# Summing both ternary weights' magnitudes when they land, in an attention and feed-forward block on eight cores

## The chip, the cores and the metric

The kernel runs on all 8 cores of one Trainium2 chip. Each core computes one batch entry of 1024 tokens by itself, with its own copies of the weights, and the cores exchange nothing. The metric is the device time in microseconds of the slowest core. Engines: PE is TensorE (PEld its weight loads), DVE VectorE, ACT ScalarE, POOL GpSimd, SP the engine that issues every transfer of this kernel.

## What is computed

All inputs are float32; x is (8, 1024, 256), the attention weight W (768, 256), W1 (1024, 256), W2 (256, 1024).

```python
# attention, one head; the softmax runs over axis 1, the queries
qkv = einsum('bsd,fd->bsf', x, W) + b
q, k, v = split(qkv, 3)
attn = softmax(einsum('bik,bjk->bij', q, k) / 256, axis=1)
x = layernorm(x + einsum('bij,bjk->bik', attn, v))
# feed-forward with ternary weights
def ternary(w):
    scale = max(mean(abs(w)), 1e-8)          # one number for the whole matrix
    return clip(round(w / scale), -1, 1)
h = gelu(einsum('bsd,fd->bsf', x, ternary(W1)) + b1)      # exact gelu
x = layernorm(x + einsum('bsf,df->bsd', h, ternary(W2)) + b2)
```

Each ternary weight needs the mean magnitude of all its 262,144 elements before any element can be rounded. An element becomes its sign where its magnitude is over half the scale, and 0 elsewhere.

## The kernel before

A float32 operand is split in a high and a low part of the type float32r, and PE multiplies high by low, low by high and high by high. The program of each engine is written out by hand, in order, and the engines meet at semaphores; what stands later in an engine's list waits for what stands earlier.

**Stages.** The key weight and the query weight are multiplied into one matrix M, and `g` is x times M, computed in four units: units 0 and 1 for the first 512 tokens (`first_g`), 2 and 3 for the second 512 (`g_unit`). The scores of tile j (128 keys, j = 0 to 7, against 1024 queries) are 12 matmuls of 512 columns on PE, in one of three pairs of PSUM banks (`scores(j)`). For each tile DVE takes the row maximum (`row_max`, L704) and makes the bias (`exp_bias`, L712), ACT takes the exponential (L517) and rounds it to its high part p_hi (L522), and DVE subtracts for the low part p_lo (`p_low`, L720). `values(j)` on PE gives v of tile j, DVE takes it out of PSUM (`take_values`, L670), ACT scales it by the reciprocal of the sum (`v_high`, L526), and POOL makes its low part in two passes (`v_low`: v_scaled, L884, and v_hl, L888). Then PE multiplies p by v: `first_mixes` does four output tiles side by side, first their keys of tiles 0 to 4, then of tile 5, 6 and 7, and for output tile 0 it waits for p_lo and the low part of v of each key tile. After that come four more output tiles, layer norms, transposes, and the feed-forward part (`ups`, `down`), which need the ternary weights.

**PSUM banks.** `values(5)` writes bank 7, which holds unit 2 of g until DVE has made g_lo of it, so PE waits for `g_low(2)` (L676) there. `g_unit(3)` waits for `take_values(4)`, and `scores(4)` and `values(6)` for `g_low(3)`. `scores(j)` waits for the exponential of tile j - 3. The first mix waits for `take_values(7)`.

**The order on PE** here is `scores(0)`, `scores(1)`, `values(4)`, `g_unit(2)`, `scores(2)`, `g_unit(3)`, `values(5)`, `scores(3)`, `scores(4)`, `values(6)`, `scores(5)`, `values(7)`, `scores(6)`, `total_w2`, `scores(7)`, `first_mixes`.

**The ternary weights.** SP issues the load of W1 (L202), then of W2 (L203), 1 MB each, into `tern_raw`. For each weight ACT makes `abs_w` in four parts with a running sum of each (`sums`, L503) and the signs in one pass over 2048 columns (`sign`, L496). DVE adds the four sums (`abs_sums`, L681). The total over the 128 partitions comes for W1 from a partition all-reduce on POOL (L916), for W2 from a matmul with ones on PE (`total_w2`). DVE makes scale and cut of it (`thresholds`, L689 and L692) and then four passes per weight (`ternary`, L699), each comparing 512 columns of `abs_w` with the cut and multiplying by the sign. PE needs them only at `up(0)`.

**The place of that work before.** ACT does the sums and the sign of W1 ahead of the exponential of tile 0, the sign of W2 behind it, and one part of W2's sums behind each of the exponentials of tiles 1 to 4. DVE makes W1's parts 0, 1 and 2 in tiles 0, 1 and 2, W2's sum in tile 5 and its cut in tile 6. POOL does its two all-reduces (one for the attention bias, one for W1) and then `v_low(0)` to `v_low(7)`.

## Time and profile before

| what | us |
|---|---|
| time, median of 2 runs (102.44 and 103.24) | 102.84 |
| time of the profiled execution | 102.59 |
| span of its slowest core, core 1 | 100.8 |
| spans of its eight cores | 99.8 to 100.8 |
| PE busy | 94.5 (94%) |
| DVE busy | 77.1 (76%) |
| ACT busy | 60.8 (60%) |
| POOL busy | 34.9 (35%) |
| granted clock of PE, all cores | 0.995 to 1.0 |

The page of the profile is of the slowest core; the trace holds all eight. A span runs from a core's first instruction to its last, and the profiled execution's own time is 1.8 us above the largest span. Busy shares are means over the whole span, so a share says little of a stage: what a stage is worth is read from who waits for whom in it.

### The profile page before, as it was taken

How to read it: one execution, taken by the hardware profiler on the slowest of the kernel's cores; microseconds unless marked ns; L12 is line 12 of the kernel's file. 1: busy time of each engine (PE TensorE's matmuls, PEld its weight loads, DVE VectorE, ACT ScalarE, POOL GpSimd, SP SyncE). 2: the span in 40 equal slices, each digit the busy share in tenths (PEclk: the TensorE clock that was granted, in tenths of full speed). 3: DMA queues.
4: the chain of work that ended last, by engine and by line, in shares of the span. 5: the costliest groups of instructions: out<-in, count | busy, mean ns of one | idle time of the engine just before them, and what ended most of it. 6: DMA issues, size and time to landing. Idle time of an engine off the chain costs nothing.

```text
span 100.8 us, 1609 instructions; the slowest of 8 cores (99.8 to 100.8 us)
## 1 busy us (share of the span) xinstructions
PE 94.5 (94%) x547; PEld 83.2 (83%) x547; DVE 77.1 (76%) x167; ACT 60.8 (60%) x103; POOL 34.9 (35%) x68
## 2 busy tenths in 40 slices
PE   5996999999999999999999999999999999999930
PEld 5885998888888888888888888888888988899920
DVE  1136496896999999998949979779979768685770
ACT  5034739999994999679400426348998466852030
POOL 0000100100584534355702835962391250304250
PEclk9999999999999999999999999999999999999999
DMA  2989999930000000000000000000000002000123
GB/s 40 224 208 306 338 335 246 277 142 0 0 3 0 0 0 3 7 0 0 0 0 0 0 0 7 3 0 0 0 0 0 0 0 74 37 3 37 67 104 104
DMA packets 2456, 6.46 MB, mean 64 GB/s; under 512 B 272, under 2 KB 784, under 8 KB 2192
## 3 DMA queue, kind: packets, MB, share of 16 engines
q1 hardware_dynamic: 2448, 6.36, 21.3%
q8 instruction: 4, 0.07, 0.3%
q14 instruction: 4, 0.03, 0.1%
HBM read 5.31 MB, written 1.05 MB: 63 GB/s over the span
## 4 chain that ended last, share of the span: by engine, by line
PE 84%; DMA 7%; SPq 1%; DVE 1%; ACT 1%; POOL 1%; issue 1%; POOLq 1%; DVEq 0%; ACTq 0%
PE psum L222 59%; PE psum L373 13%; DMA p_f<-in_x_t 7%; PE psum L372 6%; PE psum L369 2%; PE psum L395 2%; PE psum L370 1%; SPq L196 1%; PE psum L287 1%; ACT xt_hi L482 1%; POOLq L42 1%; POOL rstd L898 1%; PE psum L292 0%; DVE stats L747 0%; DVE x L739 0%
## 5 line engine op out<-in xcount | busy, mean ns | idle before, releaser
L373 PE MATMUL psum<-v_hl,p_hi 128*128 128x512 f32 x56 | 20.0, 395 | 0.0
L532 ACT ACTIVATE x<-x,shift,rstd 128x256 f32<-128x256 f32 x11 | 6.6, 600 | 19.5 <-POOL shift L902 19.3
L372 PE MATMUL psum<-v_hl,p_lo 128*128 128x256 f32 x56 | 15.7, 280 | 0.0
L549 ACT ACTIVATE p_f<-psum,column 128x512 f32<-128x512 f32 x16 | 10.7, 687 | 3.3 <-PE psum L222 3.3
L222 PE MATMUL psum<-xt_hi,g_lo 128*128 128x512 f32 x32 | 12.6, 393 | 0.0
L222 PE MATMUL psum<-xt_hi,g_hi 128*128 128x512 f32 x32 | 12.5, 391 | 0.0
L222 PE MATMUL psum<-xt_lo,g_hi 128*128 128x512 f32 x32 | 12.5, 390 | 0.0
L373 PEld LDWEIGHTS psum<-v_hl,p_hi 128*128 128x128 f32 x56 | 10.5, 188 | 2.1
L720 DVE TENSOR_TENSOR p_lo<-p_f,p_hi 128x1024 fp32r<-128x1024 f32 x8 | 11.2, 1394 | 0.5 <-ACT p_hi L522 0.5
L898 POOL TENSOR_TENSOR rstd<-mean_var,neg_half 128x1 f32<-128x1 f32 x16 | 9.9, 617 | 3.7 <-DVE mean_var L751 3.7
L372 PEld LDWEIGHTS psum<-v_hl,p_lo 128*128 128x128 f32 x56 | 10.5, 188 | 0.4
L517 ACT ACTIVATE p_f<-psum,s_bias 128x1024 f32<-128x1024 f32 x8 | 8.9, 1114 | 2.9 <-DVE s_bias L712 2.8
L888 POOL TENSOR_TENSOR v_hl<-v_scaled,v_hl 128x256 fp32r<-128x256 f32 x8 | 7.8, 978 | 7.5 <-ACT v_hl L526 7.1
L704 DVE TENSOR_REDUCE s_max<-psum 128x1 f32<-128x1024 f32 x8 | 9.7, 1214 | 0.8 <-PE psum L222 0.8
L222 PE MATMUL psum<-x1t_lo,w 128*128 128x512 f32 x32 | 10.1, 398 | 0.0
L222 PE MATMUL psum<-x1t_hi,w 128*128 128x512 f32 x32 | 10.1, 395 | 0.0
L896 POOL TENSOR_TENSOR neg_mean<-zero,mean_var 128x1 f32<-128x1 f32 x11 | 2.4, 221 | 19.3 <-DVE mean_var L751 19.3
L884 POOL TENSOR_TENSOR v_scaled<-v_f,p_rsum 128x256 f32<-128x256 f32 x8 | 5.7, 716 | 9.8 <-issue 7.1
L522 ACT ACTIVATE p_hi<-p_f 128x1024 fp32r<-128x1024 f32 x8 | 8.4, 1053 | 0.0
L739 DVE TENSOR_TENSOR x<-psum,x 128x256 f32<-128x256 f32 x15 | 6.3, 423 | 2.6 <-PE psum L222 2.4
L222 PE MATMUL psum<-w,h_lo 128*128 128x256 f32 x32 | 7.7, 280 | 0.0
L222 PE MATMUL psum<-w,h_hi 128*128 128x256 f32 x32 | 7.7, 279 | 0.0
(106 smaller groups left out, 222.6 us busy)
## 6 DMA issues: line engine op xcount, KB each, us to landing
tern_raw<-in_w_t SPq DMA_DIRECT2D x2, 1024.0 KB, 12.0
x<-in_x SPq DMA_DIRECT2D x2, 512.0 KB, 15.7
out<-x SPq DMA_DIRECT2D x3, 256.0 KB, 2.4
wqk<-in_w_qk SPq DMA_DIRECT2D x2, 257.0 KB, 3.2
p_f<-in_x_t SPq DMA_DIRECT2D x2, 256.0 KB, 5.9
p_f<-in_x_t SPq DMA_DIRECT2D x1, 512.0 KB, 7.7
wv_raw<-in_w_v SPq DMA_DIRECT2D x1, 256.0 KB, 7.0
out<-x SPq DMA_DIRECT2D x2, 128.0 KB, 2.0
```

The costliest lines, as they stand in the source:

```text
L222: last = nc.tensor.matmul(dst, lhs, rhs, start=start and n == 0, stop=stop and n == len(terms) - 1)
L372: nc.tensor.matmul(*low, start=False, stop=False)
L373: last = nc.tensor.matmul(*high, start=False, stop=j == TILES - 1)
L517: nc.scalar.activation(p_f[:, j % 2, :], ps_scores(j), ACT.Exp, bias=s_bias[:, j:j + 1], accum_out=p_sum[:, j:j + 1]).then_inc(exp_done, 1)
L522: nc.scalar.activation(p_hi[:, j, :], p_f[:, j % 2, :], ACT.Copy).then_inc(p_hi_set, 1)
L532: nc.scalar.activation(x1[:, i, :], x1[:, i, :], ACT.Identity, bias=shift[:, k:k + 1], scale=rstd[:, k:k + 1]).then_inc(normed_act, 1)
L549: nc.scalar.activation(h_f[:, u % RH, :], ps_h[u], ACT.Gelu, bias=b1_col[:, u % FC:u % FC + 1]).then_inc(gelu_done, 1)
L704: nc.vector.tensor_reduce(s_max[:, j:j + 1], ps_scores(j).rearrange("p a n -> p (a n)"), AX_X, ALU.max, negate=True).then_inc(max_set, 1)
L720: nc.vector.tensor_tensor(p_lo[:, j, :], p_f[:, j % 2, :], p_hi[:, j, :].bitcast(F32), ALU.subtract).then_inc(p_lo_set, 1)
L739: nc.vector.tensor_tensor(x1[:, i, :], ps_acc[k][:, 0:D], x1[:, i, :], ALU.add).then_inc(acc_free, 1)
L888: nc.gpsimd.tensor_tensor(v_hl[:, j, 1, :], v_scaled[:], v_hl[:, j, 0, :].bitcast(F32), ALU.subtract).then_inc(v_lo_set, 1)
L898: nc.gpsimd.tensor_tensor(rstd[:, k:k + 1], mean_var[:, k, 1:2], neg_half[:], ALU.pow).then_inc(rstd_set, 1)
```

## The change

ACT now makes the magnitudes and sums of both weights ahead of the exponential of tile 0, then the signs of W1 behind the high part of tile 0 and the signs of W2 behind that of tile 2. Both totals over the partitions are made by POOL (`totals`), the second once DVE has added W2's four sums in tile 1, and both ahead of `v_low(0)`. The matmul `total_w2`, its buffer in PSUM, its semaphore and a memset on DVE are gone. DVE makes W1's cut in tile 1, W2's in tile 2, and W1's ternary parts 0, 1, 2 in tiles 2, 3, 4; part 3 and all of W2's parts stand where they stood.

```diff
@@ -452,7 +442,7 @@
             scores(4)
             values(6); scores(5)
             values(7); scores(6)
-            total_w2(); scores(7)
+            scores(7)
             first_mixes()
...
-            def total_w2():
-
-                pe.wait_ge(abs_summed, W2 + 1)
-                pe.wait_ge(v_taken, TILES - 1)
-                products(ps_sums, [(ones[:], part_sum[:, W2, :])]).then_inc(abs_psum, 1)
-
             def mix_part(i, js):
...
-                    elif i == 2:
-
-                        pe.wait_ge(scale_set, W2 + 1)
                     elif i < 4:
...
@@ -582,8 +572,8 @@
             g_high(0)
             g_high(1)
-            sums(W1, range(PARTS))
-            sign(W1)
+            for n in (W1, W2):
+                sums(n, range(PARTS))
             for j in range(TILES):
                 exponentials(j)
                 if j == 1:
@@ -591,10 +581,8 @@
                 if j:
                     v_high(j - 1)
                 p_high(j)
-                if j == 0:
-                    sign(W2)
-                elif j <= PARTS:
-                    sums(W2, [j - 1])
+                if j in (0, 2):
+                    sign([W1, None, W2][j])
                 if j == 1:
                     g_high(DC + 1)
...
             def thresholds(n):
 
-                if n == W1:
-                    dve.wait_ge(total_set, 1)
-                else:
-                    dve.wait_ge(abs_psum, 1)
-                nc.vector.tensor_scalar(scale[:, n:n + 1], [total[:, 0:1], ps_sums[:, 0:1]][n], 1.0 / (D * FF), MIN_SCALE,
+                dve.wait_ge(total_set, n + 1)
+                nc.vector.tensor_scalar(scale[:, n:n + 1], total[:, n:n + 1], 1.0 / (D * FF), MIN_SCALE,
                                         ALU.mult, ALU.max).then_inc(scale_set, 1)
...
@@ -813,26 +797,22 @@
                 row_max(j)
                 if j:
                     softmax_sums(j - 1)
-                else:
-                    abs_sums(W1)
                 exp_bias(j)
-                if j == 0:
-                    thresholds(W1)
-                    ternary(W1, 0)
-                if j == 5:
-                    abs_sums(W2)
+                if j < 2:
+                    abs_sums(j)
                 if j:
                     p_low(j - 1)
-                if j == 6:
-                    thresholds(W2)
                 if j == 1:
+                    thresholds(W1)
                     take_values(4)
-                    ternary(W1, 1)
                     g_low(2)
                 if j == 2:
                     g_low(3)
                     take_values(5)
-                    ternary(W1, 2)
+                    thresholds(W2)
+                    ternary(W1, 0)
+                if j in (3, 4):
+                    ternary(W1, j - 2)
                 if j in (4, 5):
                     take_values(j + 2)
...
+            def totals(n):
+                pool.wait_ge(abs_summed, n + 1)
+                nc.gpsimd.partition_all_reduce(total[:, n:n + 1], part_sum[:, n:n + 1], P,
+                                               bass.bass_isa.ReduceOp.add).then_inc(total_set, 1)
+
             pool.wait_ge(bqk_set, 2)
             nc.gpsimd.partition_all_reduce(dot_total[:], dot_sum[:], P, bass.bass_isa.ReduceOp.add).then_inc(dot_summed, 1)
-            pool.wait_ge(abs_summed, 1)
-            nc.gpsimd.partition_all_reduce(total[:, 0:1], part_sum[:, W1, 0:1], P,
-                                           bass.bass_isa.ReduceOp.add).then_inc(total_set, 1)
+            totals(W1)
+            totals(W2)
             pool.wait_ge(const_set, CONSTS)
             for j in range(TILES):
                 v_low(j)
```

Left out of the diff: the one-column `part_sum`, the constant CONSTS (7, now 6), `abs_sums` writing that column, and the names of the buffer and semaphore that are gone.

On ACT, from the unit g_high(1) of the first half to the exponential of tile 1 (p_f), before:

```order
L510 ACTIVATE g_hi<-psum,g_bias 128x512 [waits g_psum,bias_set] x2
L503 ACTIVATE abs_w,abs_part<-tern_raw 128x512 [waits w1_loaded]
L503 ACTIVATE abs_w,abs_part<-tern_raw 128x512 x3
L496 ACTIVATE w<-tern_raw 128x2048 [waits w1_loaded]
L517 ACTIVATE p_f,p_sum<-psum,s_bias 128x1024 [waits bias_ready]
L522 ACTIVATE p_hi<-p_f 128x1024 [waits exp_done]
L496 ACTIVATE w<-tern_raw 128x2048 [waits w2_loaded]
L517 ACTIVATE p_f,p_sum<-psum,s_bias 128x1024 [waits bias_ready]
```

and with the change:

```order
L500 ACTIVATE g_hi<-psum,g_bias 128x512 [waits g_psum,bias_set] x2
L493 ACTIVATE abs_w,abs_part<-tern_raw 128x512 [waits w1_loaded]
L493 ACTIVATE abs_w,abs_part<-tern_raw 128x512 x3
L493 ACTIVATE abs_w,abs_part<-tern_raw 128x512 [waits w2_loaded]
L493 ACTIVATE abs_w,abs_part<-tern_raw 128x512 x3
L507 ACTIVATE p_f,p_sum<-psum,s_bias 128x1024 [waits bias_ready]
L512 ACTIVATE p_hi<-p_f 128x1024 [waits exp_done]
L486 ACTIVATE w<-tern_raw 128x2048 [waits w1_loaded]
L507 ACTIVATE p_f,p_sum<-psum,s_bias 128x1024 [waits bias_ready]
```

The four passes over W2, with their wait for its load, now stand ahead of the first exponential, and the sign pass between the first two exponentials is W1's.

On DVE, from the low part of tile 1 (p_lo, in tile 2's turn) on to tile 3, before:

```order
L720 TENSOR_TENSOR p_lo<-p_f,p_hi 128x1024 [waits p_hi_set]
L676 SCALAR_TENSOR_TENSOR g_lo<-psum,g_bias,g_hi 128x512 [waits g_hi_set]
L670 TENSOR_TENSOR v_f<-psum,v_bias 128x258 [waits v_psum]
L699 SCALAR_TENSOR_TENSOR w<-abs_w,cut,w 128x512 [waits sign_set,cut_set]
L704 TENSOR_REDUCE s_max<-psum 128x1 [waits s_psum]
L716 RECIPROCAL p_rsum<-p_sum 128x1 [waits exp_done]
L712 TENSOR_SCALAR s_bias<-s_max,v_f 128x1 [waits max_set,v_taken]
L720 TENSOR_TENSOR p_lo<-p_f,p_hi 128x1024 [waits p_hi_set]
```

and with the change:

```order
L704 TENSOR_TENSOR p_lo<-p_f,p_hi 128x1024 [waits p_hi_set]
L663 SCALAR_TENSOR_TENSOR g_lo<-psum,g_bias,g_hi 128x512 [waits g_hi_set]
L657 TENSOR_TENSOR v_f<-psum,v_bias 128x258 [waits v_psum]
L673 TENSOR_SCALAR scale<-total 128x1 [waits total_set]
L676 TENSOR_SCALAR cut<-scale 128x1 [waits scale_set]
L683 SCALAR_TENSOR_TENSOR w<-abs_w,cut,w 128x512 [waits sign_set,cut_set]
L688 TENSOR_REDUCE s_max<-psum 128x1 [waits s_psum]
L700 RECIPROCAL p_rsum<-p_sum 128x1 [waits exp_done]
L696 TENSOR_SCALAR s_bias<-s_max,v_f 128x1 [waits max_set,v_taken]
L704 TENSOR_TENSOR p_lo<-p_f,p_hi 128x1024 [waits p_hi_set]
L683 SCALAR_TENSOR_TENSOR w<-abs_w,cut,w 128x512 [waits sign_set,cut_set]
L688 TENSOR_REDUCE s_max<-psum 128x1 [waits s_psum]
```

W2's scale and cut have come in ahead of tile 2's ternary pass, and a ternary pass ahead of the row maximum of tile 4; one more stands in tile 4.

On POOL, from the first all-reduce to the low part of tile 0 (ISA rows without names load code), before:

```order
L914 ISA
L914 ISA dot_total<-dot_sum 128x1 [waits bqk_set]
L916 ISA total<-part_sum 128x1 [waits abs_summed]
L884 ISA
L884 TENSOR_TENSOR v_scaled<-v_f,p_rsum 128x256 [waits rsum_set,const_set]
L888 TENSOR_TENSOR v_hl<-v_scaled,v_hl 128x256 [waits v_scaled_set,v_hi_set]
```

and with the change:

```order
L899 ISA
L899 ISA dot_total<-dot_sum 128x1 [waits bqk_set]
L895 ISA total<-part_sum 128x1 [waits abs_summed] x2
L864 ISA
L864 TENSOR_TENSOR v_scaled<-v_f,p_rsum 128x256 [waits rsum_set,const_set]
L868 TENSOR_TENSOR v_hl<-v_scaled,v_hl 128x256 [waits v_scaled_set,v_hi_set]
```

A second all-reduce for the weights, which waits for the second of DVE's sums, now stands ahead of the code load and of `v_low(0)`.

## Rows read from the trace of the kernel before

**Rows 1.** Page, parts 1 and 2: busy us and share; busy tenths in 40 slices.

```profile
PE 94.5 (94%) x547; PEld 83.2 (83%) x547; DVE 77.1 (76%) x167; ACT 60.8 (60%) x103; POOL 34.9 (35%) x68
...
PE   5996999999999999999999999999999999999930
```

**Rows 2.** Cores view: span and granted clock of each core.

```profile
core 1: 100.8 us, clock 1.000
...
core 6: 100.4 us, clock 0.998
```

**Rows 3.** Chain of waits, core 1: start us, us, what.

```profile
10.75 31.69 PE psum L222 x166
```

**Rows 4.** Timeline of PE, core 1: start us, us, instruction, [idle before <-releaser].

```profile
39.31 0.28 PE L222 MATMUL psum<-part_sum,ones 128*128 128x2 f32 x2
39.45 0.48 PE L222 MATMUL psum<-xt_hi,g_lo 128*128 128x512 f32 x1
39.76 0.40 PE L222 MATMUL psum<-xt_lo,g_hi 128*128 128x512 f32 x1
...
42.28 0.39 PE L369 MATMUL psum<-v_hl,p_hi 128*128 128x512 f32 x1
...
52.03 0.27 PE L372 MATMUL psum<-v_hl,p_lo 128*128 128x256 f32 x1
```

**Rows 5.** Source view of the load of W2, core 6: issue; landing.

```profile
L203 SPq DMA_DIRECT2D tern_raw<-in_w_t x1: 710/710/710, 4.9 to 4.9; - x1
...
DMA to landing us min/median/max: 13.2/13.2/13.2
```

**Rows 6.** Timeline of ACT, core 6.

```profile
14.48 0.64 ACT L503 ACTIVATE abs_w<-tern_raw 128x512 f32<-128x512 f32 x1 [1.94 <-DMA tern_raw<-in_w_t]
...
16.95 1.90 ACT L496 ACTIVATE w<-tern_raw 128x2048 fp32r<-128x2048 f32 x1
18.76 1.09 ACT L517 ACTIVATE p_f<-psum,s_bias 128x1024 f32<-128x1024 f32 x1
...
23.82 0.68 ACT L510 ACTIVATE g_hi<-psum,g_bias 128x512 fp32r<-128x512 f32 x1
```

**Rows 7.** Timelines of DVE and PE, core 6.

```profile
24.54 0.75 DVE L676 SCALAR_TENSOR_TENSOR g_lo<-psum,g_bias,g_hi 128x512 fp32r<-128x512 f32 x1 [0.98 <-ACT g_hi L510]
...
25.75 0.41 PE L222 MATMUL psum<-wv_hi,xt_hi 128*128 128x258 f32 x2
```

**Rows 8.** Timelines of DVE and PE, core 7.

```profile
24.65 0.75 DVE L676 SCALAR_TENSOR_TENSOR g_lo<-psum,g_bias,g_hi 128x512 fp32r<-128x512 f32 x1 [1.19 <-ACT g_hi L510]
...
25.55 0.48 PE L222 MATMUL psum<-wv_hi,xt_hi 128*128 128x258 f32 x2 [0.21 <-DVE g_lo L676]
```

**Rows 9.** Timeline of DVE, core 1.

```profile
19.58 0.75 DVE L699 SCALAR_TENSOR_TENSOR w<-abs_w,cut,w 128x512 fp32r<-128x512 f32 x1
...
29.15 1.00 DVE L699 SCALAR_TENSOR_TENSOR w<-abs_w,cut,w 128x512 fp32r<-128x512 f32 x1
...
39.34 0.41 DVE L670 TENSOR_TENSOR v_f<-psum,v_bias 128x258 f32<-128x258 f32 x1
...
42.65 0.14 DVE L689 TENSOR_SCALAR scale<-psum 128x1 f32<-128x1 f32 x1
...
42.90 1.22 DVE L704 TENSOR_REDUCE s_max<-psum 128x1 f32<-128x1024 f32 x1
```

**Rows 10.** Timeline of POOL, core 1.

```profile
26.26 0.60 POOL L884 TENSOR_TENSOR v_scaled<-v_f,p_rsum 128x256 f32<-128x256 f32 x1 [7.09 <-issue]
...
33.45 0.74 POOL L888 TENSOR_TENSOR v_hl<-v_scaled,v_hl 128x256 fp32r<-128x256 f32 x1 [1.40 <-ACT v_hl L526]
...
44.26 0.61 POOL L884 TENSOR_TENSOR v_scaled<-v_f,p_rsum 128x256 f32<-128x256 f32 x1 [0.48 <-DVE p_rsum L716]
...
47.42 1.45 POOL L884 TENSOR_TENSOR v_scaled<-v_f,p_rsum 128x256 f32<-128x256 f32 x1
49.01 1.00 POOL L888 TENSOR_TENSOR v_hl<-v_scaled,v_hl 128x256 fp32r<-128x256 f32 x1
```

More of the change, by code:

```diff
@@ L65, in postln_block_kernel @@
         PART = D * FF // P // PARTS
-        abs_part, part_sum = sb("abs_part", [P, 2, PARTS]), sb("part_sum", [P, 2, 2])
+        abs_part, part_sum = sb("abs_part", [P, 2, PARTS]), sb("part_sum", [P, 2])
         dot_sum = sb("dot_sum", [P, 1])
@@ L636, in setup @@
                 nc.vector.memset(zero[:], 0.0).then_inc(const_set, 1)
-                nc.vector.memset(part_sum[:], 0.0).then_inc(const_set, 1)
                 nc.vector.memset(v_bias[:, D + 1:DV], 0.0).then_inc(const_set, 1)
```

7 lines of the change are left out of this document (3 added, 4 removed).

## The prediction

> **What bounds the kernel now.** I read the page first, then the cores, the chain, and then the timelines of one engine at a time around the change. PE is busy for 94.5 of 100.8 us and in nearly every slice [rows 1]. The chain of waits says the same more sharply: from 10.75 us on it is one unbroken run of matmuls, the first piece alone 31.69 us long [rows 3], and it leaves PE only at 94.8 us, for the last norm. So work on ACT, DVE and POOL costs nothing as long as it arrives before PE asks, and moving it earlier can give nothing back: PE waits for none of it on core 1. The cores lie close together (core 1 at 100.8 us, core 6 at 100.4) [rows 2], and the slowest decides, so a wait must be looked for on each of them. One such wait exists already: on core 7 `values(5)` starts 0.21 us late because DVE's g_lo of unit 2 is late, 0.90 us after that g_lo started (24.65 to 25.55) [rows 8]. This is the spot that the change touches.
>
> **The matmul that goes.** `total_w2` starts at 39.31 and the scores behind it at 39.45 and 39.76 [rows 4]. From 39.76 to 42.28 there are eleven steps of 0.23 us. Two steps take 0.45 us where one is needed, so PE saves **0.22 us**. Its waits, and that of output tile 2 for W2's scale, cost nothing now, since PE doesn't stop there. The memset that goes lies at the start of DVE, where DVE waits for a load afterwards: nothing.
>
> **The first wait that comes.** ACT must now have W2 before the first exponential. Core 6 is the worst case: the load is issued at 4.9 us and lands 13.2 us later, at 18.1 [rows 5]. W1's four parts take from 14.48 to 16.95, 2.47 us [rows 6]. W2's four parts are equal in form and then run from 18.1 to 20.6, so the exponential of tile 0 starts at 20.6 instead of 18.76 [rows 6], 1.8 us late. Of these, 1.1 us are a pure wait for the load, and the rest is a sign pass of 1.90 us replaced by sums of 2.47 us. Behind that exponential ACT's list is equally long up to g_hi of unit 2, since W1's sign pass stands where W2's stood, both over 2048 columns. Nothing gives the 1.8 us back there: before, DVE idled 0.98 us for that g_hi [rows 7]. So g_hi moves from 23.82 to 25.6, g_lo from 24.54 to 26.35, and `values(5)` can start 0.90 us after that, at 27.25, as core 7 measured it [rows 8]. PE is there at 25.75 [rows 7]: it stands for **1.5 us** on core 6. Taken over the other cores the bounds are 0.6 us (if W2 has landed when W1's parts are done, only 0.6 us of the delay remain, and core 7 shows a core with no slack at all) and 1.5 us. I take 1.5, because the slowest core counts and core 6 is only 0.4 us shorter than core 1. Behind `values(5)`, `g_low(3)` comes in the same distance from `g_low(2)` as before, so `scores(4)` finds it just ready; no second charge. `take_values(4)` gets W1's thresholds ahead of it and follows a p_low that is also late, which may move a part of this wait forward to `g_unit(3)`, but it is the same wait.
>
> **The second wait, on DVE's list.** From tile 2 on DVE has more to do than before. W2's thresholds cost 0.25 us (42.65 to 42.90) [rows 9] in tile 2 instead of tile 6, which evens out by tile 7. Two ternary passes of W1 have moved from tiles 0 and 1, where they lay in idle time, into tiles 3 and 4. A pass takes 0.75 us alone and 1.00 where POOL works beside it (19.58, 29.15) [rows 9]. Two such passes and some collisions of the p_low passes make 1.3 to 1.9 us; I take 1.5, in the lower half, because only the tiles in which POOL catches up are in question. DVE's lag at tile 7 is then 1.8 + 1.5 = 3.3 us on core 6, and ACT and POOL follow DVE from tile to tile: v_scaled already waits for DVE's p_rsum [rows 10]. Who feels it? The first mix needs `take_values(7)`, done at 39.75 (39.34 + 0.41) [rows 9] for a PE that comes at 42.28 [rows 4]: 2.5 us of slack. PE itself is 1.5 - 0.2 = 1.3 us late, so the slack shrinks by 2.0: covered, but barely. The matmuls of key tile 7 read v_hl of tile 7, done at 50.01 (49.01 + 1.00) [rows 10], at 52.03 [rows 4]: 2.0 us of slack, which shrinks by 2.0. So this wait is just about to open, and its bounds are 0 (collisions as before) and 0.5 us (with 1.9 instead of 1.5, and a ternary pass beside it). I take **0.3 us**.
>
> What sets this term is how DVE and POOL share. v_scaled takes 0.61 us alone and 1.45 for tile 7, where DVE's p_low runs beside it; v_hl takes 0.74 alone and 1.00 there [rows 10]. The work is the same, so one waits for the other. By these rows the term is 0.3; with the durations of undisturbed passes v_hl of tile 7 would be done 1.1 us earlier and the term would be 0, 103.7 us in all. The Trainium skill (SBUF — State Buffer, Who interferes with whom) states for a DVE instruction with two SBUF inputs against a GpSimd one that reads SBUF that whoever issues first holds the shared interface for the whole instruction and the other blocks fully. By that rule, the trace agrees, and each ternary pass newly placed in tiles 2 to 4 can lose a whole POOL pass, which is the upper end, 104.2 us.
>
> **POOL.** Its second all-reduce waits for W2's sums (tile 1 on DVE, behind the reciprocal that needs the first exponential, so near 22 us), and only then the code load follows, visible as 7.09 us of "issue" before v_scaled of tile 0 at 26.26 [rows 10]. Before, that gap opened at 19.17; now at about 22.5, so v_low(0) starts near 29.5. v_low then needs 0.61 + 0.74 us and two short gaps a tile, against the 2.8 us of a tile's scores (39.45 to 42.28) [rows 4], and it is up with DVE again by tile 3 or 4, long before 42.3. No cost of its own, but it runs beside DVE's passes meanwhile. Signs of W2 in tile 2 find ACT idle (it waited for DVE's bias in tile 3), and part 3 of W1 and all of W2's ternary parts stay where they were: nothing for `up(0)`.
>
> **The sum.** Core 6: 100.4 + 1.5 - 0.2 + 0.3 = 102.0 us, against the 100.8 us of core 1, which was the slowest: +1.2. The profiled execution took 102.59 us, 1.8 above its span, so the changed one should take 103.8. The median of the two runs is 0.25 above that execution, so against it the sum is 104.0 us. I give 104.0.
>
> **Rivals.** (1) *Only a small wait.* The load lands earlier on the core that matters, or core 1 stays the slowest with about the 0.6 to 0.7 us that W2's longer sums alone cost it, and the second wait stays shut: 100.8 + 0.7 - 0.2, +0.5, 103.3 us. For it speaks that landings differ from run to run; against it that core 6, 0.4 us behind, needs only 1.1 us to overtake. (2) *Nothing is felt.* If the delay of the exponential stays under PE's slack at `values(5)` on every core, only the matmul's 0.22 us are left: 102.6 us. Core 7 with its existing 0.21 us wait speaks against it. The same number holds if W2's sums are taken while they would have waited anyway. (3) *Slower than 2%.* DVE becomes the bound between tiles 2 and 7. It decides from the point where its lag on the worst core is over 3.3 us: then each further tenth goes straight into the waits of the first mixes for `take_values(7)` and for v_hl of tile 7. If five passes of DVE in tiles 2 to 5 (three ternary, two p_low) each lose the 0.3 us and more that one lost at 29.15, and the two POOL passes of a tile lose their turn as well, 1.4 us come on top: 105.4 us. For it speaks that POOL now catches up in just these tiles, against it that v_scaled and v_hl alone fill only 1.35 of a tile's 2.8 us.
>
> **How the numbers follow.** Chances: my sum with both waits 0.62, rival (1) 0.15, rival (2) 0.08, rival (3) 0.15. The likeliest case alone spans 103.5 (shorter first wait, second at 0) to 104.7. The range must reach to the small wait and into rival (3): **103.0 to 105.2 us**. About 2% (2.06 us) is what a measurement of this kernel can tell from no change, so slower begins at 104.9: rival (3) makes 0.15, faster by 2% has no mechanism here (0.02 for error), and 0.83 remain within.
>
> **What would show it.** On ACT: abs_w eight times in a row with an idle before the fifth that ends at the landing of W2 (0.5 to 1.1 us), and the first exponential near 20.2 to 20.6. On PE: an idle before `values(5)` that names DVE g_lo, 0.7 to 1.5 us, on all cores and the longest where W2 lands last; then no part_sum matmul, and a smaller idle near 52 us at the matmuls of key tile 7 that names POOL v_hl. On DVE: the row maximum of tile 7 2.5 to 3.3 us later. On POOL: two totals, the second near 22, and v_scaled of tile 0 near 29.5. Wrong would be the forecast if PE shows no idle at `values(5)` (then rival 2), if PE stands at the first mix for v_f (rival 3), or if the idles are there and later stages make them up, which I exclude because PE has no idle time after 10.75 us that could absorb them.

## The result, and the profile after

The changed kernel takes **104.24 us** (median of 11 runs, 103.78 to 104.74), the kernel before 102.68 us in the same rounds (median of 10). The ratio is 1.0149 [1.0115, 1.0183]: 1.5% slower, which is within the 2% and still clearly not nothing. The forecast was 104.0 us with 103.0 to 105.2. This ratio, and the ratios, ranges and medians of the experiments, leave out executions in which one die ran at a lower clock or that took over 1.5% more than the fastest of their kernel.

| profiled execution, us | before | after |
|---|---|---|
| its own time | 102.59 | 104.53 |
| span of its slowest core | 100.8 (core 1) | 102.7 (core 2) |
| spans of the eight cores | 99.8 to 100.8 | 101.4 to 102.7 |
| granted clock | 0.995 to 1.0 | 0.989 to 1.0 |

The page after, parts 1 and 2, to be read against [rows 1]:

```profile
PE 95.1 (93%) x545; PEld 82.5 (80%) x545; DVE 77.8 (76%) x166; ACT 61.0 (59%) x103; POOL 34.7 (34%) x69
...
PE   5979989997699999999999999999999999999930
```

PE's busy time has hardly changed, 94.5 and 95.1 us, but two slices of 2.6 us each, from 23 to 28 us, have fallen to 7 and 6, in a stretch that was full before. The waits of PE between 9 and 98 us name them. Core 2 (who is waited for: us in total, times, longest):

```profile
PE psum L221 <- DVE g_lo L663: 1.1, 2, 0.8
PE psum L221 <- DVE v_f L657: 0.5, 1, 0.5
```

**The first stop** on core 2, on ACT, DVE and PE in turn. Columns as in [rows 4]: start, us, what, idle before and what ended it.

```profile
15.21 0.63 ACT L493 ACTIVATE abs_w<-tern_raw 128x512 f32<-128x512 f32 x1 [1.92 <-DMA tern_raw<-in_w_t]
...
18.62 0.63 ACT L493 ACTIVATE abs_w<-tern_raw 128x512 f32<-128x512 f32 x1 [0.84 <-DMA tern_raw<-in_w_t]
...
21.09 1.09 ACT L507 ACTIVATE p_f<-psum,s_bias 128x1024 f32<-128x1024 f32 x1
...
26.17 0.68 ACT L500 ACTIVATE g_hi<-psum,g_bias 128x512 fp32r<-128x512 f32 x1
...
24.80 0.42 DVE L657 TENSOR_TENSOR v_f<-psum,v_bias 128x258 f32<-128x258 f32 x1
26.88 0.75 DVE L663 SCALAR_TENSOR_TENSOR g_lo<-psum,g_bias,g_hi 128x512 fp32r<-128x512 f32 x1 [1.66 <-ACT g_hi L500]
...
25.36 0.70 PE L221 MATMUL psum<-xt_hi,m_hi 128*128 128x512 f32 x2 [0.52 <-DVE v_f L657]
...
27.77 0.48 PE L221 MATMUL psum<-wv_hi,xt_hi 128*128 128x258 f32 x2 [0.77 <-DVE g_lo L663]
```

The fifth of ACT's sums waits 0.84 us for W2 and the exponential of tile 0 starts at 21.09; `g_hi` of unit 2 follows 5.08 us behind it, g_lo at 26.88, and PE, which stood 0.52 us before `g_unit(3)`, stands 0.77 us more before `values(5)`. The chain of waits of core 2, which before was one run of matmuls there, now goes through W2's load (start us, us, what):

```profile
4.94 13.66 DMA tern_raw<-in_w_t
...
18.62 2.56 ACT abs_w L493 x8
21.19 1.10 ACT p_f L507 x2
...
26.88 0.76 DVE g_lo L663
```

On core 6 the same chain starts from a load that landed at 18.09 and ends here (ACT, ACT, PE), to be read against [rows 6, 7]:

```profile
18.09 0.63 ACT L493 ACTIVATE abs_w<-tern_raw 128x512 f32<-128x512 f32 x1 [0.18 <-DMA tern_raw<-in_w_t]
...
20.56 1.10 ACT L507 ACTIVATE p_f<-psum,s_bias 128x1024 f32<-128x1024 f32 x1
...
27.24 0.48 PE L221 MATMUL psum<-wv_hi,xt_hi 128*128 128x258 f32 x2 [0.78 <-DVE g_lo L663]
```

**The second stop** on core 2, on DVE, POOL and PE, to be read against [rows 9, 10, 4]:

```profile
31.44 1.19 DVE L683 SCALAR_TENSOR_TENSOR w<-abs_w,cut,w 128x512 fp32r<-128x512 f32 x1
...
34.31 1.50 DVE L704 TENSOR_TENSOR p_lo<-p_f,p_hi 128x1024 fp32r<-128x1024 f32 x1 [0.17 <-issue]
35.74 0.74 DVE L683 SCALAR_TENSOR_TENSOR w<-abs_w,cut,w 128x512 fp32r<-128x512 f32 x1
...
39.38 0.74 DVE L683 SCALAR_TENSOR_TENSOR w<-abs_w,cut,w 128x512 fp32r<-128x512 f32 x1
...
46.66 1.21 DVE L688 TENSOR_REDUCE s_max<-psum 128x1 f32<-128x1024 f32 x1
...
22.83 0.38 POOL L895 PARTITION_ALL_REDUCE total<-part_sum  x1 [3.40 <-DVE part_sum L668]
30.59 0.60 POOL L864 TENSOR_TENSOR v_scaled<-v_f,p_rsum 128x256 f32<-128x256 f32 x1 [7.38 <-issue]
31.34 0.74 POOL L868 TENSOR_TENSOR v_hl<-v_scaled,v_hl 128x256 fp32r<-128x256 f32 x1
...
35.92 1.16 POOL L868 TENSOR_TENSOR v_hl<-v_scaled,v_hl 128x256 fp32r<-128x256 f32 x1 [1.18 <-ACT v_hl L516]
...
39.77 0.95 POOL L868 TENSOR_TENSOR v_hl<-v_scaled,v_hl 128x256 fp32r<-128x256 f32 x1 [1.40 <-ACT v_hl L516]
...
51.19 1.45 POOL L864 TENSOR_TENSOR v_scaled<-v_f,p_rsum 128x256 f32<-128x256 f32 x1
52.78 1.00 POOL L868 TENSOR_TENSOR v_hl<-v_scaled,v_hl 128x256 fp32r<-128x256 f32 x1
...
53.52 0.39 PE L363 MATMUL psum<-v_hl,p_hi 128*128 128x512 f32 x1
53.92 0.36 PE L362 MATMUL psum<-v_hl,p_lo 128*128 128x256 f32 x1
54.12 0.40 PE L363 MATMUL psum<-v_hl,p_hi 128*128 128x512 f32 x1
```

v_hl of tile 7 is done at 52.78 + 1.00 = 53.78, and the matmul that needs it starts at 53.92, 0.40 us behind the start of the one before it. Before, the same two starts lay 0.23 us apart, 52.03 [rows 4] being the second and this the first (PE, core 1):

```profile
51.80 0.39 PE L373 MATMUL psum<-v_hl,p_hi 128*128 128x512 f32 x1
```

The page books no idle for it, since the matmul at 53.52 is listed as busy for 0.39 us: a stop of this size shows in the starts only.

So I cut PE's work at starts that every version has, and compare the pieces. A runs from `scores(0)` to `g_unit(3)`, B on to `values(5)`, C to `values(6)`, D to the first mix (its first v_hl matmul), E to the first transpose. Behind that, the time to the second transpose (11.00 to 11.03 us) and from there to the last feed-forward matmul (25.15 or 25.16) is the same on every core, before and after: **PE wins or loses nothing after 62 us.** Us, lowest and highest of eight cores, worked out from starts in PE's timelines:

| kernel | A | B | C | D | E |
|---|---|---|---|---|---|
| before | 10.30-10.53 | 1.39-1.78 | 6.16-6.26 | 9.92-9.93 | 17.78-17.79 |
| after | 10.60-11.20 | 2.40-2.42 | 6.24-6.29 | 9.68-9.79 | 17.91-18.24 |
| core 2 before | 10.40 | 1.40 | 6.16 | 9.93 | 17.79 |
| core 2 after | 11.15 | 2.41 | 6.29 | 9.76 | 18.23 |

Core 2 adds 0.75 in A, 1.01 in B, 0.13 in C, -0.17 in D and 0.44 in E, 2.16 us together; its `scores(0)` also started 0.70 us later in this execution (14.21 against 13.51). Its first transpose so moves from 59.19 to 62.05, by 2.86, and its span from 99.8 to 102.7. The starts of `scores(0)` spread from 13.3 to 14.4 us over the cores in either kernel (13.30 to 14.43 before, 13.48 to 14.34 after). Before, that start largely decides how the cores rank. In the changed kernel it no longer does: the cores reach their first transpose in exactly the order of their first exponentials (core 2 at 21.09 last, core 0 at 20.11 first), and a core whose PE starts early, as core 7 at 13.48, only stands longer (A and B 13.61 us together).

### The profile page after: what moved, and what is told of

It is laid out like the page before. It is cut to its first block, busy times and chain, and to the rows that moved or that the text cites. A ratio compares the mean times of both kernels' runs of the same rounds, so it can differ in the third digit from the quotient of the medians.

```text
span 102.7 us, 1604 instructions; the slowest of 8 cores (101.4 to 102.7 us)
## 1 busy us (share of the span) xinstructions
PE 95.1 (93%) x545; PEld 82.5 (80%) x545; DVE 77.8 (76%) x166; ACT 61.0 (59%) x103; POOL 34.7 (34%) x69
## 4 chain that ended last, share of the span: by engine, by line
PE 67%; DMA 13%; ACT 8%; SPq 4%; DVE 2%; issue 2%; POOL 1%; POOLq 1%; DVEq 0%; ACTq 0%
PE psum L221 43%; DMA tern_raw<-in_w_t 13%; PE psum L363 13%; PE psum L362 7%; ACT abs_w L493 2%; ACT p_f L507 2%; PE psum L359 2%; ACT w L486 2%; PE psum L385 2%; SPq L192 1%; PE psum L360 1%; SPq L201 1%; SPq L195 1%; DVE g_lo L663 1%; POOLq L42 1%
## 5 line engine op out<-in xcount | busy, mean ns | idle before, releaser
L522 ACT ACTIVATE x<-x,shift,rstd 128x256 f32<-128x256 f32 x11 | 6.6, 600 | 18.5 <-POOL shift L882 18.5
L868 POOL TENSOR_TENSOR v_hl<-v_scaled,v_hl 128x256 fp32r<-128x256 f32 x8 | 7.1, 884 | 7.2 <-ACT v_hl L516 6.8
L876 POOL TENSOR_TENSOR neg_mean<-zero,mean_var 128x1 f32<-128x1 f32 x11 | 2.4, 222 | 17.9 <-DVE mean_var L735 17.9
```

Source lines behind the costliest of these rows:

```text
L522: nc.scalar.activation(x1[:, i, :], x1[:, i, :], ACT.Identity, bias=shift[:, k:k + 1], scale=rstd[:, k:k + 1]).then_inc(normed_act, 1)
L868: nc.gpsimd.tensor_tensor(v_hl[:, j, 1, :], v_scaled[:], v_hl[:, j, 0, :].bitcast(F32), ALU.subtract).then_inc(v_lo_set, 1)
```

## The experiments

My theory behind the result: two waits in a row. The first exponential is late, because it waits for W2 and for four more passes; PE feels it at `g_unit(3)` and `values(5)`. DVE's list is then longer in tiles 2 to 4, and PE feels that at tile 7's v_hl. The rivals: that the second total on POOL makes the second stop; that one of the two waits alone carries the time; that the load's landing, and not the four passes, is the whole of the first.

**The matmul alone (e2).** The kernel before without `total_w2`. It leaves out W2's own total: W2's scale is made from W1's.

```diff
-            total_w2(); scores(7)
+            scores(7)
...
-                nc.vector.tensor_scalar(scale[:, n:n + 1], [total[:, 0:1], ps_sums[:, 0:1]][n], 1.0 / (D * FF), MIN_SCALE,
+                nc.vector.tensor_scalar(scale[:, n:n + 1], total[:, 0:1], 1.0 / (D * FF), MIN_SCALE,
```

> The kernel before without total_w2 and its waits alone; W2's scale is taken from W1's total. Theory: PE saves 0.22 us between values(6) and the first mix and nothing else moves: 102.5 us against 102.7, ratio 0.998. Rival (taking the matmul away lets PE run into a stop that it hid): the same segment is 0.22 us shorter but a later one as much longer, ratio 1.000.

Measured: 102.55 us, ratio 0.999 [0.9963, 1.0017]. D is 9.68 on every core instead of 9.92 to 9.93, and no other piece moves beyond the scatter of before (E 17.78 to 17.79). The matmul is worth 0.24 us, which is too little for the total time to show; the pieces show it.

**Without the wait for W2 (e1).** The changed kernel, with ACT's second four sums reading W1 again, so that they take the same time and wait for nothing. It leaves out W2's own magnitudes, so what it computes is not the whole block.

```diff
-                act.wait_ge(tern_loaded[n], 16)
+                act.wait_ge(tern_loaded[W1], 16)
...
-                    nc.scalar.activation(abs_w[:, n, some], tern_raw[:, n, some], ACT.Abs,
+                    nc.scalar.activation(abs_w[:, n, some], tern_raw[:, W1, some], ACT.Abs,
```

> The changed kernel, but the four parts of W2's sums read W1's weights and so wait for W1's load alone (W2's scale is then W1's; the same passes run). Theory (the first wait is ACT's late first exponential, made of the wait for W2's load and of longer sums): the fifth abs_w follows the fourth at once, the first exponential starts 4.9 us after the first abs_w instead of 5.9, and PE's two stops before g_unit(3) and values(5), 1.2 to 1.6 us together, shrink by that 0.8 to 1.0 us; time about 103.3 us, 0.9 below the changed kernel, still about 0.6 above the kernel before. Rival (DVE's longer list, not the load, makes the stops): they stay at 0.77 us before values(5), and the time stays at 104.2 us.

Measured: 102.99 us, ratio 1.0037 [1.0012, 1.0062]; so the wait for the load is worth some 1.1% of the 1.5%. A falls back to 10.30 to 10.45 and B to 1.51 to 2.26. What is left is the longer list: the first exponential starts 4.9 us behind the first sum on every core, where it was 4.3 to 4.5 us before, since four sums outlast a sign pass by 0.6 us. E however stays at 17.92 to 18.23. Core 0 of this run, POOL and then PE:

```profile
50.90 0.99 POOL L868 TENSOR_TENSOR v_hl<-v_scaled,v_hl 128x256 fp32r<-128x256 f32 x1
...
51.63 0.39 PE L363 MATMUL psum<-v_hl,p_hi 128*128 128x512 f32 x1
52.03 0.36 PE L362 MATMUL psum<-v_hl,p_lo 128*128 128x256 f32 x1
```

PE is there 1.9 us earlier than core 2 of the changed kernel (51.63 against 53.52) and still takes 0.40 us from start to start, for a v_hl that is done at 51.89 (0.14 us ahead of the start, as in the changed kernel). Taking the first wait away moved PE and the chain behind it by about the same, so the second stop stays. On some cores it even opens earlier, at the first mix, for `take_values(7)`: D is up to 10.02 us here, 0.34 more than in e2, on core 4:

```profile
42.20 0.50 PE L359 MATMUL psum<-v_hl,p_hi 128*128 128x512 f32 x1 [0.18 <-DVE v_f L657]
```

**W1's parts back in tile 1 (e3).** The changed kernel, with the ternary parts 0 and 1 ahead of `g_low(2)` and part 2 in tile 2; nothing of them is left in tiles 3 and 4. The computation is complete.

```diff
                     take_values(4)
+                    ternary(W1, 0)
+                    ternary(W1, 1)
                     g_low(2)
...
                     thresholds(W2)
-                    ternary(W1, 0)
-                if j in (3, 4):
-                    ternary(W1, j - 2)
+                    ternary(W1, 2)
```

> The changed kernel with W1's ternary parts 0 and 1 put back on DVE into tile 1, between take_values(4) and g_low(2), where DVE waits 1.66 us for ACT, and part 2 into tile 2. Theory (the second wait is DVE's lag from the passes moved into tiles 3 and 4): the row maximum of tile 7 comes 1.3 to 1.6 us earlier, the first wait stays, since W1's signs are ready 4.0 us after the first exponential began and g_hi only 5.8, and the 0.1 to 0.5 us that PE loses between the first mix and the transposes go: 103.9 us, 0.3 below the changed kernel. Rival (the second wait is POOL's late start behind the code load): the 0.1 to 0.5 us stay and the time is 104.2 us.

Measured: 103.81 us, ratio 1.0114 [1.0082, 1.0145]. E is back at 17.78 to 17.79 on all cores and D at 9.68: the second stop is gone. The first is not (PE's waits, core 2, whose W2 landed at 17.6):

```profile
PE psum L221 <- DVE g_lo L663: 1.0, 2, 0.8
```

DVE idles 1.66 us ahead of g_lo of unit 2 in the changed kernel (the row at 26.88), and that is where these passes find room: the lag at tile 7 falls although they run earlier. From the first exponential to the row maximum of tile 7 it takes 23.5 to 23.9 us on the cores, as before (23.8 to 24.3), instead of 25.1 to 25.6. In time it buys little, 0.3 to 0.4% against the first round of the changed kernel and 0.1% against its second (e7, below). The intervals overlap, so that the second stop costs time at all rests on the pieces and not on the ratios.

**Without the second total (e4).** The changed kernel with only W1's all-reduce on POOL. It leaves out W2's own total: W2's scale is made from W1's.

```diff
-                dve.wait_ge(total_set, n + 1)
+                dve.wait_ge(total_set, 1)
...
             totals(W1)
-            totals(W2)
```

> The changed kernel without the second all-reduce on POOL (W2's scale is taken from W1's total); POOL loads its code behind the first one. Theory: v_low(0) starts 3.6 us earlier, near 26 us, but POOL follows DVE by tile 3 in both, so v_hl of tile 7 comes at most 0.3 us earlier (fewer collisions in tiles 2 and 3), and the time is 104.1 to 104.2 us. Rival (POOL's late start makes the second wait): the PE time from the first mix to the transposes falls to the 17.78 us of before on all cores, and the time to 103.8 us.

Measured: 104.20 us (three executions), ratio 1.0147 [1.01, 1.0194], as the changed kernel. POOL does start tile 0 earlier, at 25.35 to 27.05 instead of 29.38 to 30.59, and E does fall, to 17.80 to 17.89. But C grows to 6.25 to 6.48: POOL now works in tiles 1 and 2, and g_lo of unit 3 comes up to 0.3 us later. The trace names the pass (POOL and DVE, core 2):

```profile
27.80 0.74 POOL L868 TENSOR_TENSOR v_hl<-v_scaled,v_hl 128x256 fp32r<-128x256 f32 x1
...
28.07 1.55 DVE L704 TENSOR_TENSOR p_lo<-p_f,p_hi 128x1024 fp32r<-128x1024 f32 x1
```

This p_lo, which stands ahead of g_lo of unit 3, takes 1.54 to 1.62 us on the five cores on which C is 6.40 or more, and 1.21 or 1.22 us on the three on which C is 6.25, as on all cores of the changed kernel. Counted from the first exponential, which holds PE in all of these kernels, the first transpose starts after 40.5 to 41.0 us in the changed kernel, 40.4 to 40.7 here and 40.4 in e3. So POOL's late start does have a part in the second stop, some 0.16 us in the mean of the cores, about half of it, which three executions are too few to show in the time.

**Later parts alone (e6).** The kernel before, with W1's cut made in tile 1 and its ternary parts in tiles 2, 3 and 4. The computation is complete.

```diff
-                if j == 0:
-                    thresholds(W1)
-                    ternary(W1, 0)
...
                 if j == 1:
+                    thresholds(W1)
                     take_values(4)
-                    ternary(W1, 1)
                     g_low(2)
...
-                    ternary(W1, 2)
+                    ternary(W1, 0)
+                if j in (3, 4):
+                    ternary(W1, j - 2)
```

> The kernel before with only DVE's part of the change for W1: its cut in tile 1, its ternary parts 0, 1, 2 in tiles 2, 3, 4 (W2's sum and cut stay in tiles 5 and 6, ACT, POOL and PE as before). Theory (the second wait needs both shifts): the row maximum of tile 7 comes 1.2 to 1.6 us later than before, v_hl of tile 7 is done at about 51.5 instead of 50.0 us, still ahead of PE at 52.0, and the time stays at 102.7 us, ratio 1.000. Rival (DVE's lag alone opens the wait): the PE time from the first mix to the transposes grows by 0.1 to 0.5 us over 17.78, 102.9 to 103.2 us.

Two executions, 103.21 and 104.61 us, are too few for a ratio, so only the pieces are read. E is 17.78 to 17.79, but that does not show that the longer list leaves v_hl of tile 7 in time. The list opens another stop ahead of it, on core 2:

```profile
39.60 0.38 PE L222 MATMUL psum<-part_sum,ones 128*128 128x2 f32 x2 [0.33 <-DVE part_sum L681]
39.84 0.48 PE L222 MATMUL psum<-xt_hi,g_lo 128*128 128x512 f32 x1
```

`total_w2` has to wait for DVE's sum in tile 5, and D grows to 10.13 to 10.63. PE is held there and comes to tile 7 that much later. Without this stop and the matmul, PE on core 2 would reach its first transpose at 59.6 us, while v_hl of tile 7 (done at 51.55) allows 59.8 by the 8.27 us that lie between the two in the changed kernel: an estimate from these rows, by which the second stop would open here on five of the cores, by up to 0.3 us. So DVE's lag alone is enough for it, and the theory that it takes both shifts isn't borne out. The prediction had not seen `total_w2` as a place that DVE's lag would reach; the change takes it away in the same stroke, and that is the one thing the two halves of the change do for each other. Core 3 shows one thing more: B is 2.36 us there, with a stop of 0.77 us before `values(5)`, though ACT's list is that of before. Its PE began early (13.40) and its W1 landed late (15.1), so the exponential came 6.0 us behind `scores(0)`: the load of W1 alone can open the first stop.

**Both stops removed (e8).** Parts back in tile 1, as above, and the second four sums reading W1, so that it, too, leaves out W2's own magnitudes. The diff is the sum of those two.

> e3_ternary_in_tile_1 and e1_no_load_wait together: W1's ternary parts 0 and 1 in tile 1 and W2's sums taken from W1's weights, so without the wait for W2's load. Theory (the time is the later of two chains, PE's own from its stop before values(5) and DVE's through v_hl of tile 7): with DVE relieved the second stop is shut, 17.78 us from the first mix to the transposes, and the first is the 0.1 to 0.8 us of e1: 102.7 to 102.9 us, ratio 1.000 to 1.002, against 1.0037 with e1 alone. Rival (the two shares of the loss are one and the same and e1 has all of it): as e1, ratio 1.004.

Measured: 102.50 to 103.47 us, ratio 1.0009 [0.9965, 1.0052]. A and B together are 11.84 to 12.96 us against 11.69 to 12.25 before, which is what is left of the first stop now that only the four sums' 0.6 us delay the exponential; D gives 0.24 back, and E is 17.78 to 17.79. With e1 and e3 this gives four corners, from different rounds: both stops +1.5% (1.0149), only the parts in their late place +0.4% (1.0037), only the wait for the load +1.1% (1.0114), neither +0.1% (1.0009). About three quarters of the loss is the wait for the load and a quarter is DVE's list, and within these intervals the two add up; the intervals of the two corners that differ by DVE's list alone overlap both times.

**The changed kernel again (e7)**, in the round with the next ones.

> The changed kernel itself, timed on the same chip as the two others: 104.2 us, ratio 1.015, with PE's stops before g_unit(3), before values(5) and at the matmuls of key tile 7 on all or nearly all cores.

Measured: 103.81 us, ratio 1.0124 [1.0085, 1.0163]. A 10.33 to 10.75, B 1.96 to 2.42, E 17.88 to 18.24: the stops return, the first a little shorter. Between two rounds the change thus costs 1.2 to 1.5%.

**The sums where W2's sign stood (e5).** Both totals still by POOL, W1's sums and sign first, W2's sums behind the first exponentials, its total near 27 us. The computation is complete.

```diff
-            for n in (W1, W2):
-                sums(n, range(PARTS))
+            sums(W1, range(PARTS))
+            sign(W1)
...
+                if j == 0:
+                    sums(W2, range(3))
+                if j == 1:
+                    sums(W2, [3])
...
+                if j == 0:
+                    abs_sums(W1)
+                    thresholds(W1)
+                    ternary(W1, 0)
+                if j == 2:
+                    abs_sums(W2)
```

> Both totals by POOL and no matmul, as in the change, but ACT keeps W1's sums and sign ahead of the first exponential; three parts of W2's sums (3 x 0.61 = 1.83 us) stand where W2's sign (1.80) stood, the fourth where its first part stood, W2's sign behind the high part of tile 2; DVE's ternary passes stay in tiles 0 to 2, W2's sum goes to tile 2 and its cut to tile 6. Theory: the first exponential and g_hi keep their times of before, so no stop before values(5); POOL's second total comes near 27.5 us, its code load ends near 35, and v_low catches up by tile 5, so that the matmul's 0.22 us are all that changes: 102.5 us against 102.7, ratio 0.998. Rival (POOL, now 9 us late, isn't up by the first mix's tile 4 at 43.7 us): PE stops inside the first mixes for v_hl, 0.5 to 2 us, 103 to 104.5 us.

Measured: 106.83 and 108.17 us, ratio 1.0473 [1.0401, 1.0545], clearly slower. The theory was wrong by about 5 us, and the rival's number was too small as well. The first stop is gone, as expected (A 10.30 to 10.45, B 1.40 to 1.65). But POOL now waits for the second sum until 27 us and loads its code for the elementwise passes after that. The timeline of POOL, core 1:

```profile
27.24 1.28 POOL L902 PARTITION_ALL_REDUCE total<-part_sum  x1 [8.39 <-DVE part_sum L672]
36.15 0.61 POOL L871 TENSOR_TENSOR v_scaled<-v_f,p_rsum 128x256 f32<-128x256 f32 x1 [7.63 <-issue]
```

PE's waits on that core:

```profile
PE psum L362 <- POOL v_hl L875: 3.1, 2, 2.1
```

And windows of it (from:to, us, busy us of PE, PEld, DVE, ACT and POOL with the number of instructions, granted clock, DMA share, GB/s):

```profile
42.50:45.00 2.50, 1.18 (x5) 0.60 (x4) 2.46 (x4) 2.11 (x4) 2.07 (x4) 1.00 0.00 0
45.00:47.00 2.00, 0.04 (x1) 0.07 (x1) 1.88 (x4) 1.98 (x4) 1.71 (x3) 0.64 0.00 0
47.00:50.00 3.00, 3.00 (x10) 2.61 (x11) 3.00 (x4) 1.23 (x2) 2.71 (x3) 0.50 0.02 5
50.00:53.00 3.00, 3.00 (x12) 2.53 (x11) 1.08 (x2) 0.00 (x0) 2.57 (x4) 0.60 0.00 0
53.00:56.00 3.00, 3.00 (x19) 2.64 (x18) 0.00 (x0) 0.00 (x0) 0.31 (x1) 1.00 0.00 0
```

v_low of tile 0 starts at 36.15, ten microseconds later than before [rows 10]; PE stands 3.1 us in the first mixes, does next to nothing from 45 to 47 us, and after that runs at a granted clock of 0.50 and 0.60 for six microseconds. Half of 3 us and 0.4 of 3 us are 2.7 us more. 3.1 and 2.7 make 5.8, and the core's span is 106.4 against 100.8 before. POOL's start, which costs next to nothing in the changed kernel at 30 us, costs 5 us at 36.

**x held back (e9, e10).** The kernel with W1's parts in tile 1 (e9) and the kernel before (e10), in which SP issues x and the columns only when W1 has landed, to give W2 the queues. The computation is complete.

```diff
             sp.dma_start(tern_raw[:, W2, :], w2_t.rearrange("p a b -> p (a b)")).then_inc(tern_loaded[W2], 16)
+            sp.wait_ge(tern_loaded[W1], 16)
```

> e3_ternary_in_tile_1 with SP issuing the two loads of x and that of the columns only once W1 has landed, so that they don't share the queue with W2 (all of the computation is done). Theory: W2 lands 1 us or more earlier, about when W1's parts are done, ACT's idle before the fifth abs_w goes, the first exponential comes 4.9 to 5.0 us after the first abs_w, and the time is 102.6 to 102.9 us, ratio 0.999 to 1.002. Rival (the loads don't share much, or x is now late): W2 lands at 17.3 to 18 us as before and the ratio stays at 1.011.

> The kernel before with the same hold on the loads of x and the columns. Theory: W1 may land some tenths earlier, but the first exponential then waits for DVE's bias at 18.9 us, and PE has no stop to lose: ratio 1.000. Rival (earlier weights give PE something back): ratio 0.996 or less.

Measured: 103.25 us, ratio 1.0056 [1.003, 1.0083], half way between the theory of e9 and its rival, and for the same edit on the kernel before 102.67 us, 1.0007 [0.9979, 1.0036], as expected. The source view of the load on core 1 of e9:

```profile
L202 SPq DMA_DIRECT2D tern_raw<-in_w_t x1: 758/758/758, 4.9 to 4.9; - x1
...
DMA to landing us min/median/max: 12.4/12.4/12.4
```

And ACT's fifth sum and first exponential there, in the timeline:

```profile
17.31 0.63 ACT L494 ACTIVATE abs_w<-tern_raw 128x512 f32<-128x512 f32 x1 [0.38 <-DMA tern_raw<-in_w_t]
...
19.77 1.10 ACT L508 ACTIVATE p_f<-psum,s_bias 128x1024 f32<-128x1024 f32 x1
```

The wait shrinks to 0.38 us here and B stays at 1.65 to 2.42, so the load still isn't there in time. Whether holding x back brings W2 earlier at all is open. The times of W2's landing in the profiled executions (issue plus the time to landing, cores 0 to 7):

| kernel | W2 has landed at, us | slowest span, us |
|---|---|---|
| before | 18.0 17.7 17.1 17.5 17.6 17.7 18.1 17.3 | core 1, 100.8 |
| after | 17.6 18.1 18.6 18.3 18.5 17.8 18.1 17.9 | core 2, 102.7 |
| parts in tile 1 | 18.6 17.6 17.6 17.5 17.2 17.6 17.8 17.7 | core 0, 102.1 |
| parts in tile 1, x held back | 17.0 17.3 17.3 17.8 17.4 17.3 17.3 17.2 | core 1, 102.0 |
| before, x held back | 17.7 18.5 17.4 17.4 17.4 17.4 17.7 17.1 | core 6, 100.9 |

The fourth row is earlier than the third, but the fifth, with the same edit, is no earlier than the first. In the second and third kernel the slowest core is the one on which W2 landed last, at 18.6 both times. In the fourth that core, core 3 with 17.8, is still the last at the first transpose (60.67 us), but core 1, there at 60.17, ends 0.8 us later than it, because its last store took longer to land (SP waits 2.8 us for it, and 1.5 us on core 3). Where no exponential waits for W2, its landing doesn't matter. The version with x held back is the best of the changed line with the whole computation, still 0.6% behind the kernel before, and none of the versions beats it.

## Why the prediction was right and where it wasn't

**What bounds the kernel.** Right for what it was used for: no later stage made the waits up, and the pieces after the first transpose are equal to 0.03 us. It holds only while PE is the bound, though. From its first exponential on, each core of the changed kernel is led by ACT's and DVE's lists (below).

**The matmul, -0.22 us.** Right in size: 9.92 to 9.68, 0.24 us, with the matmul taken out by itself (e2) too.

**The first wait, 1.5 us.** Right in mechanism and place. On core 6, on which it was worked out, the first exponential was forecast at 20.6 and starts at 20.56, `values(5)` at 27.25 and starts at 27.24. That core's PE had begun 0.22 us later, so it stood 1.27 us (A +0.26, B +1.01). What the sum mis-sized is the worst case: the load was taken to land at 18.1, as on core 6 in the trace of before [rows 5], and landed at 18.6 on core 2, where A and B gain 1.76 us. On core 2 `values(5)` starts at 27.77, 0.52 us behind the forecast 27.25, which is the 0.5 us of the landing. A landing from one execution is one draw: over the executions of the table above it lies between 17.0 and 18.6 us. Of eight cores the last counts, so the landing to reckon with is a late one, 18.6 and not 18.1.

The wait also split in two: PE already stops for v_f of tile 4 ahead of `g_unit(3)`, as the prediction allowed, and the rest comes at `values(5)`. From `g_unit(3)` to `values(5)` it then takes 2.40 to 2.42 us on all eight cores, since both hang on the first exponential by way of the same list. "No second charge" behind `values(5)` was nearly right: C changes by -0.01 to +0.13 us from core to core, and the first pair of matmuls after the stop takes 0.48 us instead of 0.41 (the rows at 27.24 and 25.75 [rows 7]), which is most of it.

**The second wait, 0.3 us.** Right in place, and a little small: E is up by 0.12 to 0.46 us, and with what shows in D (0.08 and 0.11) it is 0.52 us on core 2 and 0.56 on core 3, just over the upper bound of 0.5. The three moved passes and the collisions were reckoned at 1.5 us of lag; from the first exponential to the row maximum of tile 7 core 6 takes 1.3 us more than before and core 2 1.7 us. On core 2 the stop is made of 0.11 us at the first mix, which is a `take_values(7)` that comes late there (D shows 0.08 us of the same), 0.17 at v_hl of tile 7 and 0.08 in the matmul behind that; the rest is in steps of a hundredth. "Covered, but barely" was thus right for six cores, and on cores 2 and 3 the cover was gone. DVE's lag at tile 7 on core 6 was forecast at 3.3 us and is 3.1 (45.70 against 42.59). What the step left out is POOL: "no cost of its own" is wrong for this stop, since E falls to 17.80 to 17.89 when POOL starts earlier (e4), and about half of that comes back in C.

Each ternary pass was reckoned at 0.75 us, 1.00 beside POOL, with the upper bound from a pass that loses its whole turn. On core 2 the three take 1.19, 0.74 and 0.74 (31.44, 35.74, 39.38). The p_low passes of tiles 2 to 6 take 1.50 to 1.55 us there, but four of these five took 1.54 before as well and the fifth 1.33, so p_low adds only 0.2 us; the prediction's upper bound of 1.9 us counted on more. v_scaled and v_hl of tile 7 repeat 1.45 and 1.00 us. The rule of the Trainium skill (SBUF — State Buffer, Who interferes with whom), that the one that issues first holds the shared interface and the other blocks, agrees: at 31.44 POOL was in a v_hl that had started at 31.34, and DVE lost 0.44 us; at 35.74 and 39.38 DVE was first, and POOL's v_hl, started at 35.92 and 39.77, took 1.16 and 0.95 us instead of 0.74. Each loss (0.44, 0.42, 0.21) is 0.14 to 0.20 us less than the time for which the two passes overlap by the rows, so here the later one doesn't quite lose the whole of it. All three moved passes did collide, but two of the losses fell on POOL, which waits up to 1.40 us for ACT between its passes there, and so they didn't add up to the upper end.

**POOL.** v_low of tile 0 was forecast near 29.5 and starts at 29.38 to 30.59.

**The sum.** Core 6 was forecast as the slowest with 102.0 us; it has 101.6, and core 2 is the slowest with 102.7. The profiled execution was forecast at 103.8 and took 104.53. The median came nearer, 104.24 against 104.0, only because it lies 0.29 us below the profiled execution where it lay 0.25 above it before. The number is right within 0.3 us, its make-up less so. The pieces of core 2 come to 2.16 us where the sum had 1.6: the first wait is 0.26 short (1.76 against 1.5), the second 0.14, C 0.13. That the sum started from core 6 and its `scores(0)` doesn't matter, since the late exponential takes up any difference in PE's start. Against the forecast 102.0 us of core 6, core 2 is 0.7 us longer: 0.5 us is the later landing, and the rest is C and the second wait.

**The rivals.** A small wait (103.3): the first stop is over its 0.6 to 0.7 us on all cores (A and B together grow by 1.24 to 1.76 us); the profiled execution of e7, in which W2 landed at 17.9 at the latest, comes nearest to it with 103.88 us. Nothing felt (102.6): refuted by the same. DVE as the bound (105.4): its point was named wrongly. DVE's lag at tile 7 on core 2 is 4.4 us, far over the 3.3 us from which each tenth was to go straight into the first mixes. That would have made 0.3 + 1.1 us of the second wait; it is 0.52 us, since on a core where the first exponential is later, PE is later too, and what counts is DVE's lag less PE's. Its mechanism, however, came true on all eight cores: the first transpose starts 8.26 to 8.28 us after v_hl of tile 7 is done on each of them, so DVE's list and POOL's passes behind it are what holds PE at the end of E. Only the price was small. Waits for POOL in the first mixes that do cost microseconds came only in e5, from POOL's start and not from DVE's passes.

**Two terms or one.** The sum added the two waits, and the four corners bear that out within their intervals. The traces show why. Both chains hang on the first exponential. PE's `values(5)` starts 6.68 or 6.69 us behind it on all eight cores of the changed kernel, and 6.67 to 6.71 us in all 61 cases, over every kernel and core here, in which the exponential starts at least 5.2 us behind `scores(0)`, whatever had made it late. Nothing else is left to make the first stop. From the exponential on, PE's own work then needs 40.4 us to the first transpose (e3), and the way through DVE's list and v_hl of tile 7 takes 40.5 to 41.0 us in the changed kernel. The second stop is the difference, 0.1 to 0.6 us. So the landing of the load moves both and sets only the first stop (e1), and the place of the parts sets the second (e3).

## What to carry to other kernels

In a kernel where one engine is busy from end to end, doing side work earlier gains nothing; it can only push what stands behind it in the same in-order list. Before moving a piece of work ahead of a critical instruction, compare the landing of the data that it reads, on the slowest core and with its scatter, with the start of that instruction, and look for the engine's existing idle time (here DVE's 1.66 us ahead of g_lo) as the place to put it. Where PE shows several stops in a row, cut its timeline at fixed starts and compare the pieces of each version: the totals alone would not have told which stop an edit removed. And look for a fixed distance between such a start and what may release it, as the 6.68 us from the first exponential to `values(5)` here: where it holds over many cores and versions, there is no second cause to look for.

## What the runs showed of the hardware

**TensorE's clock fell after stops in the middle of the kernel.** In e5 PE stood 1.03 and 2.09 us with almost no matmuls between and 0.04 us busy from 45 to 47; the granted clock then was 0.64, 0.50 and 0.60 in the next windows and 1.00 again from 53 us. In the changed kernel it stayed at 1.000 on core 2, past the stops of 0.52 and 0.77 us. The two levels are those that the Trainium skill (TensorE: Matmul & The Clock Gate, What's actually happening) gives as 1.2 and 2.4 GHz; the 0.50 of this window is the lower one.

**POOL's switch of code took 6.6 us or more.** From the last all-reduce to the first elementwise pass the traces show 6.61 to 7.71 us of "issue" in which nothing runs, wherever the all-reduce stands (before, the changed kernel, e3 and e5, all cores; one core of e10 shows 8.60). The Trainium skill (GPSIMD Engine Reference, 2.1 Instruction dispatch) puts the load of a fresh kernel at about 6 us; these four kernels show 0.6 to 1.7 us more, and the measured figure is the one to reckon with here.

**A short stop of PE costs more than its length.** The matmul behind a stop starts later than in an unbroken row: at 54.12, 0.20 us behind the one at 53.92, where it is 0.12 otherwise, and the first pair at `values(5)` takes 0.48 us where it took 0.41 [rows 7]. That is 0.07 to 0.08 us each time; on core 6 it is most of E's 0.12 us.
